# Window attention with depthwise convolutions: V in two layouts, another order of the rows, and token order picked on GpSimd

## What was changed

V is written twice. `V` holds two rows in the order in which the projection leaves them, and the attention product reads it; ScalarE and GpSimd copy it from there to `vq`, four windows innermost, which only the convolution reads now. ScalarE leaves the affine result `xf` in image order (contiguous stores), and GpSimd, which splits it into `xn`, reads it in the order of windows and tokens; `xn` loses its padding between windows. The order of the rows, the image ends and the tail are rewritten on all engines: row 0 of the next image is projected and scored before the convolution, the 16 convolution banks follow each other in another order of `ps` banks with 7 of them evicted by ScalarE (8 before), the output projection of an image's row r runs in the next image's row r + 1, and in the tail all transposes are issued before the stores.

```diff
-        CONVB = (VB, VB + 1, SB, SB + 1, QKB, QKB + 1, VB, SB, OB, OB + 1, QKB, VB + 1, SB + 1, QKB + 1, VB, SB)
+        CONVB = (VB, QKB, VB + 1, QKB + 1, SB, SB + 1, VB, VB + 1, OB, OB + 1, QKB, QKB + 1, SB, SB + 1, OB, OB + 1)
...
-        BY_ACT = (0, 2, 4, 6, 8, 10, 12, 14)
+        BY_ACT = (0, 2, 4, 6, 8, 10, 12)
...
-        xn = sb("xn", [P, 2, 2, KC, N2, DH], F16)
+        xn = sb("xn", [P, 2, 2, KC, PAD], F16)
+        V = sb("V", [P, 2, 2, N2 * CP], F16)
...
+        def in_window_order(t):
+            return t.rearrange("p (t j) -> p j t", t=T)
...
         def v_parts(u, r, b):
-            x0, n = (r * N2 + b * WB) // YW, WB // YW
-            return (vq[:, u, x0:x0 + n], ps[:, VB + b].rearrange("p (x y c) -> p x c y", x=n, y=YW))
+            return V[:, u, r % 2, b * BANK:(b + 1) * BANK], ps[:, VB + b]
+        def vq_parts(u, r, m):
+            return (vq[:, u, r * N2 // YW + m], V[:, u, r % 2, m * BANK:(m + 1) * BANK].rearrange("p (y c) -> p c y", y=YW))
...
             last = B - 1
-            turn_xc(last, 0)
-            turn_xc(last, 1)
             for r in range(N1):
-                if r + 2 < N1:
-                    turn_xc(last, r + 2)
+                turn_xc(last, r)
+            for r in range(N1):
                 store(last, r)
...
             def split_xn(g):
                 if g >= 2:
-                    pool.wait_ge(v_done, 2 * (g - 1))
+                    pool.wait_ge(qk_done, 4 * (g - 1))
...
-                nc.gpsimd.tensor_tensor(high, whole, ones[:].unsqueeze(2).unsqueeze(3).broadcast_to([P, KC, N2, T]),
-                                        ALU.mult).then_inc(xn_hi, 1)
+                for kc in range(KC):
+                    m = nc.gpsimd.tensor_tensor(high[:, kc], in_window_order(xf[:, kc]),
+                                                ones[:].unsqueeze(2).broadcast_to([P, N2, T]), ALU.mult)
+                m.then_inc(xn_hi, 1)
                 pool.wait_ge(xn_hi, g)
-                nc.gpsimd.tensor_tensor(low, whole, high, ALU.subtract).then_inc(xn_lo, 1)
+                for kc in range(KC):
+                    m = nc.gpsimd.tensor_tensor(low[:, kc], in_window_order(xf[:, kc]), high[:, kc], ALU.subtract)
+                m.then_inc(xn_lo, 1)
+            def vq_low(i, r):
...
+                for m in range(2):
+                    c = nc.gpsimd.tensor_copy(*vq_parts(1, r, m))
+                c.then_inc(vq_lo, 1)
...
-                                        vq[DH * e:DH * (e + 1), v, x, ob * DH:(ob + 1) * DH, y],
+                                        V[DH * e:DH * (e + 1), v, r % 2, j * CP + ob * DH:j * CP + (ob + 1) * DH],
...
             for i in range(B):          # TensorE
                 ahead = i + 1 < B
-                if i:
-                    conv_is_read(i - 1)
-                    scores(i * N1)
-                    project_v(i, 0, 0)
-                    project_v(i, 0, 1)
-                    project_qk(i, 1, (0, 1))
-                    project_out(i - 1, 0, OB)
                 for r in range(1, N1):
-                    if r > 1:
-                        project_qk(i, r, (0, 1))
                     project_v(i, r, 0)
+                    project_qk(i, r, (0, 1))
...
+                    project_v(i, r, 1)
                     project_qk(i, r, (2, 3))
-                    project_v(i, r, 1)
-                    if r == N1 - 1:
-                        scores(i * N1 + r)
                     if r >= 2:
                         attend(i, r - 2)
...
                     if i:
-                        project_out(i - 1, r, OB if r < 2 else QKB)
-                    if r < N1 - 1:
-                        scores(i * N1 + r)
+                        project_out(i - 1, r - 1, QKB)
+                    scores(i * N1 + r)
+                if i:
+                    project_out(i - 1, N1 - 1, OB)
                 if ahead:
                     project_qk(i + 1, 0, (0, 1))
+                    project_v(i + 1, 0, 0)
+                    project_qk(i + 1, 0, (2, 3))
                 attend(i, N1 - 2)
+                if ahead:
+                    project_v(i + 1, 0, 1)
+                    scores((i + 1) * N1)
                 convolve(i, range(FIRST))
-                if ahead:
-                    project_qk(i + 1, 0, (2, 3))
-                convolve(i, range(FIRST, SECOND))
                 attend(i, N1 - 1)
-                convolve(i, range(SECOND, BANKS))
-            conv_is_read(B - 1)
+                convolve(i, range(FIRST, BANKS))
...
-                    nc.scalar.activation(in_image_order(xf[:, kc]), pixels(xb[:, i % 2, kc], r), ACT.Identity,
+                    nc.scalar.activation(xf[:, kc].rearrange("p (a b j) -> p a b j", a=WS, b=WS),
+                                         pixels(xb[:, i % 2, kc], r), ACT.Identity,
...
+            def vq_high(i, r):
...
+                for m in range(2):
+                    c = nc.scalar.copy(*vq_parts(0, r, m))
+                c.then_inc(vq_hi, 1)
```

More of the change, by code:

```diff
@@ L66, in window_attention_block @@
         QK_ORDER = (2, 3, 0, 1)
-        CONVB = (VB, VB + 1, SB, SB + 1, QKB, QKB + 1, VB, SB, OB, OB + 1, QKB, VB + 1, SB + 1, QKB + 1, VB, SB)
+        CONVB = (VB, QKB, VB + 1, QKB + 1, SB, SB + 1, VB, VB + 1, OB, OB + 1, QKB, QKB + 1, SB, SB + 1, OB, OB + 1)
         BEFORE = [max((m for m in range(n) if CONVB[m] == CONVB[n]), default=None) for n in range(BANKS)]
-        FIRST, SECOND = 4, 8
-        BY_ACT = (0, 2, 4, 6, 8, 10, 12, 14)
+        LAST = {bank: max(n for n in range(BANKS) if CONVB[n] == bank) for bank in range(8)}
+        FIRST = 4
+        BY_ACT = (0, 2, 4, 6, 8, 10, 12)
         BY_DVE = tuple(n for n in range(BANKS) if n not in BY_ACT)
@@ L326, in _ @@
             for i in range(B):
-                for r in range(N1):
-                    g = i * N1 + r
-                    if i and r == 0:
-                        turn_xc(i - 1, 0)
[L331 to L341, removed]
+                for r in range(1, N1):
+                    if i and r >= 2:
+                        store(i - 1, r - 2)
+                    if i and r >= 3 and i + 1 < B:
+                        load(i + 1, r - 3)
+                    if i and r == 1:
+                        turn_xc(i - 1, 0)
+                    if i:
+                        turn_xc(i - 1, r)
+                    turn_p(i * N1 + r - 1)
                 if i:
+                    store(i - 1, N1 - 2)
                     store(i - 1, N1 - 1)
                 turn_p(i * N1 + N1 - 1)
+                if i and i + 1 < B:
+                    for r in range(N1 - 3, N1):
+                        load(i + 1, r)
             last = B - 1
-            turn_xc(last, 0)
-            turn_xc(last, 1)
             for r in range(N1):
-                if r + 2 < N1:
-                    turn_xc(last, r + 2)
+                turn_xc(last, r)
+            for r in range(N1):
                 store(last, r)
@@ L418, in _ @@
                 ahead = i + 1 < B
-                for r in range(N1):
+                for r in range(1, N1):
                     g = i * N1 + r
[L421 to L429, removed]
+                    if r + 1 < N1 or ahead:
+                        split_xn(g + 1)
+                    if i:
+                        xc_low(i - 1, r)
+                    if r > 1:
+                        vq_low(i, r - 1)
+                    normalise_p(g - 1)
+                    p_low(g - 1)
+                    if r == 1:
+                        vq_low(i, r - 1)
+                g = i * N1 + N1
                 if ahead:
-                    split_xn(i * N1 + N1 + 1)
-                normalise_p(i * N1 + N1 - 1)
-                p_low(i * N1 + N1 - 1)
+                    split_xn(g + 1)
+                vq_low(i, N1 - 1)
+                normalise_p(g - 1)
+                p_low(g - 1)
                 for n in BY_ACT:
@@ L498, in project_v @@
                 g = i * N1 + r
+                pe.wait_ge(xn_lo, g + 1)
                 if g:
                     pe.wait_ge(v_lo, 2 * (g - 1) + b + 1)
+                if i and r == 1:
+                    conv_read(i - 1, VB + b)
                 for j in range(b * WB, (b + 1) * WB):
@@ L514, in scores @@
                     pe.wait_ge(s_read, g)
+                if g > N1 and g % N1 == 1:
+                    conv_read(g // N1 - 1, SB)
+                    conv_read(g // N1 - 1, SB + 1)
                 for p in range(PAIRS):
@@ L557, in convolve @@
                     bank = CONVB[n]
+                    ahead = i + 1 < B
                     if n == 0:
-                        pe.wait_ge(v_lo, 2 * N1 * (i + 1))
+                        pe.wait_ge(vq_hi, N1 * (i + 1))
+                        pe.wait_ge(vq_lo, N1 * (i + 1))
                     if BEFORE[n] is not None:
[L561 to L564, removed]
+                        conv_result_read(i, BEFORE[n])
+                    elif bank in (VB, VB + 1):
+                        pe.wait_ge(v_lo, 2 * (N1 * (i + 1) + ahead))
```

(82 more changed lines are left out.)

88 lines of the change are left out of this document (40 added, 48 removed).

## What the kernel has to compute

```python
x = (x - bn_mean) * g + bn_beta                       # x: (32, 256, 56, 56)
xw = windows of 7 x 7 tokens, 64 to an image (each takes every 8th row and column)
q, k = w_qk @ xw ; v = w_v @ xw                        # 4 heads of 64
attn = softmax(q @ k.T / 8)                            # 49 x 49 for each window and head
x_spa = attn @ v
c3, c5, c7 = depthwise 3x3, 5x5, 7x7 convolutions of v inside the window
xc = x_spa * attn_w + c3 * c3_w + c5 * c5_w + c7 * c7_w + v
return shortcut + w_proj @ image_order(xc)
```

## Baseline

| what | value |
|---|---|
| median of 3 runs | 618.45 us (614.56 to 629.6) |
| profiled execution: its own time, and the span of its slowest core | 617.4 us, 615.4 us |
| busy: TensorE, VectorE, ScalarE, GpSimd | 83%, 57%, 45%, 49% of the span |
| chain of work that ended last | TensorE 69%, DMA 6%, GpSimd 6%, VectorE 6%, issue 6%, SyncE's queue 3% |
| idle time of TensorE ahead of the output projection (L597) | 40.0 us, most of it for `O<-vc` transposes |
| attention product (L548), 3072 matmuls | 98.5 us busy |
| q and k projection (L492), 768 matmuls | 147.0 us busy |

### Its profile

The page is one execution under the profiler, slowest core; times in us unless marked ns, Lnnn a source line. Parts: engine busy times, 40 slices in busy tenths (PEclk is TensorE's granted clock), DMA queues, the critical chain, the costliest instruction groups (busy, mean ns, idle before and its releaser), DMA issues.

```text
span 615.4 us, 26356 instructions; the slowest of 8 cores (604.9 to 615.4 us)
## 1 busy us (share of the span) xinstructions
PE 510.1 (83%) x12117; PEld 378.7 (62%) x12117; DVE 352.6 (57%) x542; ACT 278.5 (45%) x419; POOL 303.1 (49%) x203
## 2 busy tenths in 40 slices
PE   0878899896699999897799999878799999973453
PEld 0556676686567776676467777567577777761121
DVE  8776777753376666633466667534566666442321
ACT  2766566641475654421566545322575554115000
POOL 8235444443767657424586665426568562257000
PEclk9978998997999999996899999797999999876767
DMA  7914222122389999522699999340699974413669
GB/s 204 289 25 52 38 37 38 37 37 36 54 137 154 132 148 143 106 44 22 93 151 169 161 137 146 67 64 3 126 177 122 119 115 73 68 33 68 120 120 173
DMA packets 229885, 62.15 MB, mean 101 GB/s; under 512 B 225424, under 2 KB 229136, under 8 KB 229520
## 3 DMA queue, kind: packets, MB, share of 16 engines
q1 hardware_dynamic: 229776, 60.47, 61.9%
HBM read 14.05 MB, written 12.85 MB: 44 GB/s over the span
## 4 chain that ended last, share of the span: by engine, by line
PE 69%; DMA 6%; POOL 6%; issue 6%; DVE 6%; SPq 3%; ACT 3%; ACTq 0%; POOLq 0%
PE ps L492 22%; PE ps L548 15%; PE ps L505 13%; PE ps L597 12%; POOL O L408 4%; DMA O<-vc 4%; PE ps L521 4%; SPq L312 3%; DMA PT<-ph 2%; PE ps L578 2%; ACT vc L718 2%; DVE bna L809 2%; DVE O L872 1%; POOL ph L400 1%; PE ps L463 1%
## 5 line engine op out<-in xcount | busy, mean ns | idle before, releaser
L492 PE MATMUL ps<-xn,wqk 128*128 128x392 f16 x768 | 147.0, 341 | 9.6 <-DVE taps L899 4.5
L597 PE MATMUL ps<-O,wp 128*128 128x392 f16 x384 | 85.1, 379 | 40.0 <-DMA O<-vc 39.2
L492 PEld LDWEIGHTS ps<-xn,wqk 128*128 128x128 f16 x768 | 70.3, 98 | 66.4 <-issue 15.0
L548 PE MATMUL ps<-vc,PT 64*64 64x64 f16 x3072 | 98.5, 235 | 13.4 <-DMA PT<-ph 10.7
L548 PEld LDWEIGHTS ps<-vc,PT 64*64 64x64 f16 x3072 | 92.6, 127 | 17.9 <-DMA PT<-ph 11.2
L505 PEld LDWEIGHTS ps<-wv,xn 128*64 128x64 f16 x3072 | 88.0, 110 | 22.2 <-issue 20.1
L393 POOL TENSOR_TENSOR Pn<-Pn,rs 128x784 f32<-128x784 f32 x32 | 48.1, 1502 | 105.6 <-DVE rs L863 105.6
L505 PE MATMUL ps<-wv,xn 128*64 128x128 f16 x3072 | 98.0, 220 | 2.0 <-issue 2.0
L597 PEld LDWEIGHTS ps<-O,wp 128*128 128x128 f16 x384 | 38.6, 107 | 79.3 <-DMA O<-vc 33.7
L872 DVE TENSOR_TENSOR O<-ps,awb 128x512 f32<-128x512 f32 x64 | 41.2, 686 | 74.8 <-PE ps L548 74.8
L686 ACT ACTIVATE k<-ps 128x392 f16<-128x392 f32 x64 | 31.3, 498 | 104.0 <-PE ps L492 103.9
(11 more groups left out here) (66 smaller groups left out, 523.1 us busy)
## 6 DMA issues: line engine op xcount, KB each, us to landing
out_x<-xb SPq DMA_DIRECT2D x64, 196.0 KB, 4.0
xb<-in_x SPq DMA_DIRECT2D x34, 196.0 KB, 5.1
xb<-in_x SPq DMA_DIRECT2D x2, 1568.0 KB, 17.0
xb<-in_x SPq DMA_DIRECT2D x2, 784.0 KB, 11.2
xb<-in_x SPq DMA_DIRECT2D x2, 588.0 KB, 6.7
PT<-ph SPq DMA_TRANSPOSE x64, 4.2
O<-vc SPq DMA_TRANSPOSE x64, 4.2
O<-in_w_qk_t SPq DMA_DIRECT2D x1, 512.0 KB, 5.7
```

Source lines behind the costliest of these rows:

```text
L492: m = nc.tensor.matmul(tokens(ps[:, QKB + g % 2, 0:ROW]), wqk[:, u, kc, h * P:(h + 1) * P], xn[:, v, r % 2, kc, :, 0:T], start=(n == 0 and ...
L548: m = nc.tensor.matmul(ps[DH * e:DH * (e + 1), OB + b, jj * CP + ob * DH:jj * CP + (ob + 1) * DH], PT[DH * e:DH * (e + 1), g % 2, u, j // ...
L597: m = nc.tensor.matmul(tokens(ps[:, bank + ob, 0:ROW]), wp[:, u, e, ob * P:(ob + 1) * P], xc_t(r)[:, v, :, DH * e:DH * e + T], start=(n == ...
```

## On the chip

The edit saved 9.0% of the run time.

| | before | after |
|---|---|---|
| median | 624.03 us (4 runs) | 563.0 us (4 runs, 559.94 to 565.51) |
| ratio to before | 1 | 0.9098, 95% interval 0.8957 to 0.9239 |
| profiled execution: time, span of its slowest core | 617.4 us, 615.4 us | 559.94 us, 558.1 us |
| busy: TensorE, VectorE, ScalarE, GpSimd | 83%, 57%, 45%, 49% | 82%, 64%, 56%, 72% |

The kernel is 9% faster.

What follows compares the result with a forecast made beforehand. The prediction took TensorE to set the pace from the second image on. Its terms summed as 618 - 34 (V) - 18 (image ends) - 21 (tail) + 10 (GpSimd's lateness) = 555 us, range 528 to 592.

Steps and rivals of the forecast that it cites:

- Image ends: At the three image ends, the next image's first row moves into TensorE's waits: about 6 us an end, 18 us saved.
- Contiguous V: Attention product: reading V contiguously, not with stride four, cuts 3.04 to about 1.6 us a row, 34 us over 24 rows.
- GpSimd's lateness: Charge of 10 us added because GpSimd, with two added copies of V a row, comes late.
- GpSimd's load: GpSimd's work per row with the two added copies: 8.1 + 2 us, against a row of 12 us.
- Tail: Output projections after the last image: transposes ahead of stores bring 6.7 us a row to 4 us, 21 us saved.

## Afterwards

### Why the prediction was right, and where its steps were off

The forecast was 555 us with a range of 528 to 592 us; the kernel took 563.0 us, 0.9098 of before: 56 us gained. The forecast's sum was 34 us from a contiguous V, 18 us from the image ends and 21 us from the tail, less 10 us for a GpSimd that comes late. That the total came so near is partly luck: V less the lateness was forecast 9 us too high, the tail 7 us too high, the image ends about 10 us too low.

**Main cause of the outcome: the order at the image ends.** With the attention product put back to its old speed, and nothing else changed, the kernel still gained 41 of the 56 us; the tail is 14 of them, and the rest, some 27 us, is the order of the rows and the three image ends. At the end of an image a chain runs from the last attention product over the convolution's additions on GpSimd and VectorE, the split of `xc` on ScalarE and VectorE and the DMA transposes to the first output projection. It lasts about 18 us before the change (17.9, 18.3, 17.9 us) as after it (18.0, 20.8, 18.2 us). The change does not shorten it. It puts more of TensorE's work inside: 12 convolution banks instead of 8, and all projections of the next image's row 1 instead of row 0's scores and V and half of row 1's q and k. With the output projection alone moved up by half a row the kernel gave back 21 us; with row 0's V and scores put behind the convolution as well, 29 us. Part of that is not lost work but a projection at a lower clock and a wait for q (2.8 us at one end). With 8 of the 16 banks ahead of the last attention product again it gave back 9 us at the middle of an interval that overlaps that of the changed kernel, so the share of the split is not settled.

**Image ends, forecast 18 us: too small, and for a partly wrong reason.** The step that failed is that the next image's first row, moved into the waits, brings the gain. With its V and scores put back behind the convolution, together with what ScalarE and VectorE do for them, the kernel took 565.41 us, 4 us more, which is within the noise: the wait for P grew to 4.0 us at one end, and the moved work filled the wait for the transposes instead. What brings the gain is that the output projection comes later.

**Contiguous V, forecast 34 us: measured 15 us** (18.8 us between the spans of the two profiled executions). This is the term that was mis-sized most. The mechanism was right: with the same V read with a stride of four elements, and nothing else changed, the 96 matmuls of a row took 3.04 us instead of 1.71 us (1.6 us forecast). But the row fell from 13.2 us to 12.55 us only, not by the whole 1.33 us. Over the middle two images of the profiled executions TensorE's busy time fell by 17.5 us for it and its idle time rose by 11.6 us. GpSimd's queue held the row: it was busy 27.89 of 30 us.

**GpSimd's lateness, forecast 10 us: 9 us** by the run without its copy of V's low part, which took 553.69 us (the intervals overlap a little). This is not a term beside the 15 us of V but the reason why they are not more, so the forecast's 34 - 10 = 24 us stand against 15. Without the copy a row took 12.2 us in the median (11.8 us at best) instead of 12.5 us, and the first row behind an image end 11.8 to 13.4 us instead of 14.6 us. GpSimd's load was forecast as 8.1 + 2 us a row and came to 11.6 us. Of the 1.5 us more, 0.9 us are there because the split reads `xf` with a step of 32 bytes: 1051 and 1178 ns a part, against 844 and 952 ns where ScalarE stored token order. Most of the rest is the split in four instructions instead of two (3.6 us against 3.1 us, both from token order). The Trainium skill, GPSIMD Engine Reference, section 7 (Performance pitfalls for Q7 kernels), says that GpSimd pays about 50% more for an element when a read's step exceeds 8 bytes; the traces show the direction, and 24 to 25% for these instructions.

**Where the affine result gets its order is not seen in the time.** Put back to token order, it costs ScalarE 1048 ns instead of 706 ns, twice a row, and saves GpSimd 0.9 us a row; the kernel's ratio was 0.9045, inside the interval of the changed kernel.

**Tail, forecast 21 us: 14 us**, by the run in which SyncE and VectorE work in the old order there. The step behind this term, that stores stood ahead of the transposes, is not what the traces show. Before, VectorE's split of `xc` for the next even row stood behind the residual of the row before, which waits for that row's projection; the transposes left when the split was done, and the stores took 1.3 us of 13.4 us from one pair of rows to the next. The change also moved all splits ahead of the residuals; the two orders were not run apart. The sizes were off as well. The old tail took 5.9 us a row (eight rows in 47 us), not the 6.7 us read from one window; the new one came to 2.9 us (23 us), faster than the 4 us forecast. But the stores, now behind all transposes, left 16 us from the last projection to the end, where 5 us were left before. That end was missing from the sum.

**How far the parts add up.** V kept twice in the old order, with the copies in one plausible place, took 668.7 us, 8% more than before: ScalarE's longer queue made `xc` 3.9 us late for GpSimd, and a row took 15.2 us. So in that placing the contiguous V costs more than it gains; a better one in the old order was not tried. The parts put back one by one (29 us of image ends, 15 us of V, 14 us of tail) add up to 58 us, near the 56 us gained. That they agree so closely is in part chance, as each share is measured with the other changes in place and carries some us of noise.

### What to carry to other kernels

When a chain of nearly fixed length bounds a stage, count what the busiest engine does inside it: putting its consumer half a row earlier cost 21 us here, although the chain stayed as long. A saving on the engine that sets the pace is worth only as much as the next engine's queue allows, so compare the new row with the next busiest engine's load, strided reads included. Work that feeds a later stage (here the splits and the transposes) should not stand in any engine's queue behind work that waits for that stage's earlier results (the residuals and the stores); what is put last then has to drain at the end.

### What the runs showed of the hardware

A moving operand of f16 read with a step of 8 bytes made the matmuls of 64 columns 1.78 times as long (3.04 us against 1.71 us for 96, at a granted clock of 1.00 in the steady stretch). The Trainium skill, SBUF — State Buffer, section Door 1 (the note on cachelines), says that consecutive accesses within a 16-byte line run at full bandwidth and puts the free stride at 8 bf16 elements. By that a step of four 16-bit elements would be free; the runs show that it is not for this operand, and the measurement decides.

After a wait TensorE ran at a lower clock in some places: with the output projection moved up, the window 422.7 to 427.0 us behind a wait of 4.38 us had a granted clock of 0.61 (a mean over the window; the levels are 1.2 and 2.4 GHz, 0.5 and 1), and the stretch ahead of it, in which TensorE was busy 2.36 of 6.70 us, 0.99. (Stretch, length, busy us of TensorE, its weight loads, VectorE, ScalarE and GpSimd, granted clock, DMA share, GB/s.)

```profile
416.00:422.70 6.70, 2.36 (x22) 1.18 (x16) 3.49 (x5) 2.60 (x4) 6.62 (x5) 0.99 0.42 82
422.70:427.00 4.30, 4.25 (x32) 2.11 (x34) 0.00 (x0) 0.00 (x0) 0.82 (x1) 0.61 0.63 122
```

The wait just ahead does not decide it alone: behind waits of about 2 us the same 12 matmuls took 2.21 us in the kernel before (after 2.11 us) and 3.79 us with 8 banks ahead of the last attention product (after 1.99 us).
